# A graph network kernel: per-node norms split into five parts, attention preparation in rounds of two tiles, and the weights' scales computed inside the build

**Profiler page.** How to read it: one execution, slowest core, us unless ns; L and a number is a source line. 1 busy time by engine, 2 the same in 40 slices (tenths; PEclk the granted TensorE clock), 3 DMA queues, 4 the chain that set the end, 5 groups by cost and what they waited for, 6 DMA issues and landing times. The chain is left out here.

```text
span 1739.0 us, 62011 instructions
## 1 busy us (share of the span) xinstructions
PE 1402.9 (81%) x28544; PEld 1330.0 (76%) x28544; DVE 1189.2 (68%) x1656; ACT 900.9 (52%) x1555; POOL 23.9 (1%) x35
## 2 busy tenths in 40 slices
PE   3577776698978756779664799999978899999993
PEld 1466674698967745669664789999978899999993
DVE  7999997432236655440244998797799968788783
ACT  1588886112121221110010778878866687878871
POOL 4100000000000000000000000000000000000000
PEclk9888887798989978899955899999999999999997
DMA  3478989475759943348501223323221232323221
GB/s 91 150 230 274 277 266 263 171 244 190 240 219 350 368 172 133 133 166 291 173 0 42 83 56 90 91 63 90 60 78 52 79 91 59 94 60 90 64 60 44
DMA packets 159643, 249.91 MB, mean 144 GB/s; under 512 B 15160, under 2 KB 130357, under 8 KB 159362
## 3 DMA queue, kind: packets, MB, share of 16 engines
q1 hardware_dynamic: 158946, 244.87, 43.6%
q0 software_dynamic: 416, 0.85, 0.2%
HBM read 182.04 MB, written 63.65 MB: 141 GB/s over the span
## 5 line engine op out<-in xcount | busy, mean ns | idle before, releaser
L1748 PE MATMUL fPN<-VAL,MA 128*128 128x66 bf16 x15000 | 670.9, 196 | 37.4 <-DVE MA L1649 37.1
L1574 ACT ACTIVATE MA<-AROW,UP 128x640 bf16<-128x640 f32 x750 | 563.6, 821 | 152.1 <-PE fPN L1752 147.2
L1748 PEld LDWEIGHTS fPN<-VAL,MA 128*128 128x128 f16 x15000 | 579.5, 99 | 44.3 <-DVE MA L1649 37.4
L1752 PE MATMUL fPN<-VAL,fAC 128*128 128x132 bf16 (+1 forms) x3750 | 440.7, 227 | 0.0
L1201 PEld LDWEIGHTS PA<-HL,AB 128*128 128x128 f16 x6250 | 372.1, 100 | 48.6 <-issue 37.6
L1201 PE MATMUL PA<-HL,AB 128*128 128x128 f16 x6250 | 383.4, 223 | 26.6 <-DVE AB L1039 24.8
L1649 DVE TENSOR_TENSOR MA<-MA,fAC 128x2560 f16<-128x2560 bf16 x250 | 371.2, 1485 | 28.8 <-DMA fAC<-adj_ds_f 10.0
L1752 PEld LDWEIGHTS fPN<-VAL,fAC 128*128 128x128 f16 x3750 | 252.7, 99 | 0.0
L589 ACT ACTIVATE SG<-PW 128x400 f16<-128x400 f32 x400 | 169.2, 558 | 32.3 <-PE PW L509 32.2
L1640 DVE TENSOR_SCALAR MA<-AROW,NES 128x640 bf16<-128x640 f32 x250 | 137.1, 549 | 69.2 <-PE fPN L1752 69.1
L389 DVE TENSOR_TENSOR OH<-iota_l,KL 128x2048 f16<-128x2048 f16 x100 | 121.4, 1214 | 6.8 <-PE PW L509 5.5
(11 more groups left out here) (235 smaller groups left out, 890.9 us busy)
## 6 DMA issues: line engine op xcount, KB each, us to landing
AB<-adj_sd_f SPq DMA_DIRECT2D x100, 800.0 KB, 4.5
adj_ds_f<-SDS SPq DMA_DIRECT2D x25, 800.0 KB, 7.5
AB<-adj_ds_f SPq DMA_DIRECT2D x25, 800.0 KB, 7.7
AB<-adj_t_f SPq DMA_DIRECT2D x25, 800.0 KB, 4.5
fAC<-adj_sd_f SPq DMA_DIRECT2D x125, 160.0 KB, 2.2
fAC<-adj_ds_f SPq DMA_DIRECT2D x125, 160.0 KB, 2.2
adj_sd_f<-SG SPq DMA_DIRECT2D x12, 1600.0 KB, 7.5
adj_t_f<-SG SPq DMA_DIRECT2D x12, 1600.0 KB, 13.4
```

Of the source, the lines that this page charges most:

```text
L1574: ins = nc.scalar.activation(MA[:, k % SLOTS, h, :].bitcast(BF16), AROW[:, n % 2, h, :], ACT.Relu, bias=UP[:, w, h, k:k + 1], scale=LIFT)
L1748: nc.tensor.matmul(PN[:, bank, h * 2 * CH1:(h + 1) * 2 * CH1].rearrange("p (i n) -> p i n", i=2), MA[:, slot, h, here], pair, start=False, ...
L1752: ins = nc.tensor.matmul(PN[:, bank, 2 * SIDE:2 * SIDE + wide], AC[:, slot, here], VAL[part][:, at, SIDE:SIDE + wide], start=False, stop=F ...
```

**Timings so far.**

- median of 3 runs: 1750.06 us (1747.69 to 1751.87)
- profiled execution: 1740.78 us, of which the span is 1739.0 us
- PE busy: 1402.9 us (81%)
- DVE busy: 1189.2 us (68%)
- ACT busy: 900.9 us (52%)
- from VectorE's first instruction behind the last set's copies to the first instruction of the sweeps: 288.4 to 311.8 us
- first matmul of TYPED's preparation to the end of its two passes: 641.0 to 856.7 us
- end of the sweeps to the first instruction of the attention: 856.7 to 949.5 us
- slices 16 to 18 of 40 (652 to 783 us), PE busy tenths, granted clock tenths: 6, 7, 7 and 8, 8, 9
- slice 22 of 40 (913 to 957 us), PE busy tenths, granted clock tenths: 4 and 5

**Computes.**

```python
h = jnp.maximum(_layernorm(x, axis=-1), 0.0)
x = x + _L0_gnn_ref(h, src, dst, ...)          # relu(h@Ws1 + mean@Wn1 + b1), then the same with Ws2, Wn2
h = jnp.maximum(_layernorm(x, axis=-1), 0.0)
x = x + _L1_gnn_ref(h, edge_attr_8, edge_index, L1_gnn_W_self, L1_gnn_W_neigh)
                                               # leaky(h@Ws.T + leaky(mean@Wn.T)), divided by its length
h = jnp.maximum(_layernorm(x, axis=-1), 0.0)
x = x + _L2_gnn_ref(h, edge_index, edge_type_2, ...)
                                               # relu(sum over edges of the type's map + h@Wself.T + b)
h = jnp.maximum(_layernorm(x, axis=-1), 0.0)
x = x + _L3_gnn_ref(h, edge_index, ...)        # mean of two graph attentions
# in an attention: h = (x @ W).reshape(n, 4, 32); e_src = sum(h * a_src); e_dst = sum(h * a_dst)
# e = leaky_relu(e_src[src] + e_dst[dst]); softmax over the edges of dst; sum of h[src] * att
```

**Modification.**

- Build: the turning of five weights, their squares, column sums, square roots and scales are done at sets 32 to 62 of the build, and one of the two degree counts before the last flips. The squares go from VectorE to ScalarE, so do the copies of the turned weights.
- Sweeps: `centre` and `normalize` of a quad become five phases, each at another tile k; in TYPED the finishing of the layer before is spread over three of them. ScalarE copies the transposed tile ahead of the phases.
- Attention preparation: it moves into the block of the sweeps and goes quad by quad; both directions' features and all scores of a tile come from one matmul with 272 columns, ScalarE copies the features, and the largest feature is bounded from the weights' column norms in place of being read from all features. The scoring vectors are prepared behind the first sweep.

```diff
+    WX = sb(top, "WX", [P, len(WN) * D + 4 * HEADS])
+    W = WX[:, 0:len(WN) * D].rearrange("p (i d) -> p i d", d=D)
+    WA = WX[:, len(WN) * D:].rearrange("p (w i h) -> p w i h", w=2, i=2)
...
+                def contrast():
+                    dve.wait_ge(s["scales"], 2)
+                    nc.vector.tensor_tensor(w_of["L2_gnn_W_data"], w_of["L2_gnn_W_data"], w_of["L2_gnn_W_control"], ALU.subtract).then_inc(s["scales"], 1)
...
+                    dve.wait_ge(s["rooted"], 3)
+                    step(nc.vector.tensor_tensor(reach[:, :], roots[:, 0, :], roots[:, 1, :], ALU.add))
+                    step(nc.vector.scalar_tensor_tensor(out=reach[:, :], in0=reach[:, :], scalar=NORM_H, in1=reach2[:, :], op0=ALU.mult, op1=ALU.add))
+                    step(nc.vector.tensor_tensor(reach2[:, :], reach[:, :], reach[:, :], ALU.mult))
+                    nc.vector.reduce_sum(spans[:, 1:2], reach2[:, :], axis=AX.X).then_inc(s["scales"], 1)
...
+                def bounds():
+                    step(nc.vector.reduce_max(most[:, :], roots[:, :, :], axis=AX.X))
+                    step(nc.vector.tensor_tensor(spans[:, 3:4], most[:, 6:7], most[:, 7:8], ALU.max))
+                    step(nc.vector.tensor_tensor(feat[:, :], most[:, 9:10], most[:, 10:11], ALU.max))
...
+                    for l, i in enumerate((1, 3, 5)):
+                        nc.vector.tensor_scalar(W[:, i, :], W[:, i, :], SC[:, l, 0:1], None, ALU.mult)
+                    nc.vector.tensor_scalar(W[:, 6:8, :], W[:, 6:8, :], SC[:, 3, 0:1], None, ALU.mult)
+                    nc.vector.tensor_scalar(B[:, 2:4, :], B[:, 2:4, :], SC[:, 3, 0:1], None, ALU.mult)
...
+                    if p == 40:
+                        contrast()
+                    if p == 54:
+                        reaches()
+                    if p == 62:
+                        bounds()
...
+                    if p == SETS:
+                        degrees(0)
...
-                for d in range(2):
-                    step(nc.vector.tensor_scalar(same[:, :, :], drel[:, :, :], float(d), None, ALU.is_equal))
-                    step(nc.vector.reduce_sum(deg[:, :, d], same[:, :, :], axis=AX.X))
+                degrees(1)
                 nc.vector.tensor_copy(deg16[:, :, :].rearrange("p d i -> p i d"), deg[:, :, :]).then_inc(s["unpacked"], 1)
-                for b, i in enumerate(TURNED):
-                    dve.wait_ge(s["turned"], WTILES + b + 1)
-                    nc.vector.tensor_copy(W[:, i, :], PW[:, b % 4, 0:P]).then_inc(s["copied"], 1)
-                dve.wait_ge(s["copied"], 2 * WTILES + len(TURNED))
-                step(nc.vector.tensor_tensor(w_of["L2_gnn_W_data"], w_of["L2_gnn_W_data"], w_of["L2_gnn_W_control"], ALU.subtract))
-                nc.vector.tensor_tensor(SQ[:, :, :], W[:, 0:9, :], W[:, 0:9, :], ALU.mult).then_inc(s["scales"], 1)
-                nc.vector.tensor_tensor(b_of["L2_gnn_b_data"], b_of["L2_gnn_b_data"], b_of["L2_gnn_b_control"], ALU.subtract)
...
+                def upright():
+                    pe.wait_ge(s["inputs"], 96 + 16 * (len(WN) + len(BN) + 2))
+                    pe.wait_ge(s["copied"], 2 * WTILES)
+                    for i in range(4):
+                        ins = nc.tensor.transpose(PB[:, i * D:(i + 1) * D], W[:, TURNED[i], :], ident[:, :])
+                    ins.then_inc(s["upright"], 1)
...
+                    n = min(BANK, len(WN) * D - c * BANK)
+                    nc.tensor.matmul(PB[:, 0:n], ones[:, :], SQ[:, :, :].rearrange("p i d -> p (i d)")[:, c * BANK:c * BANK + n], start=True, stop=True).then_inc(s["totals"], 1)
...
+                    if p == 33:
+                        act.wait_ge(s["upright"], 1)
+                        nc.scalar.activation(W[:, 4:8, :], PB.rearrange("p (i d) -> p i d", d=D), ACT.Copy).then_inc(s["scales"], 1)
...
+                    if p == 42:
+                        act.wait_ge(s["scales"], 3)
+                        nc.scalar.activation(SQ[:, :, :], W[:, :, :], ACT.Square).then_inc(s["scales"], 1)
+                    if p in TOTALS:
+                        c = TOTALS.index(p)
+                        n = min(BANK, len(WN) * D - c * BANK)
+                        act.wait_ge(s["totals"], c + 1)
+                        nc.scalar.activation(roots[:, :, :].rearrange("p i d -> p (i d)")[:, c * BANK:c * BANK + n], PB[:, 0:n], ACT.Sqrt).then_inc(s["rooted"], 1)
...
+        def phases_at(k):
+
+            return [(g, p) for p in reversed(range(PHASES)) for g in range(1, QUADS) if QUAD * (g - 2) + 1 + p == k]
...
+                    def phase(l, g, p):
+
+                        t1, t2, x = quad(T1, g), quad(T2, g), quad(X, g)
+                        if l == SAGE:
+                            if p == 2:
+                                drained(l, g)
+                                nc.vector.tensor_tensor(t2, t1, own(RELU, g), ALU.add).then_inc(summed, 1)
+                            return
+                        if p == 0 and l == TYPED:
+                            leak(g)
+                        if p == 1 and l == TYPED:
+                            lengths(g)
+                        if p == 2:
+                            if l == NORMED:
+                                drained(l, g)
+                                step(nc.vector.tensor_tensor(t2, t1, own(SAGE, g), ALU.add))
+                                step(nc.vector.tensor_tensor(x, x, t2, ALU.add))
+                            if l == TYPED:
+                                unit_length(g)
+                            centre(g, T1)
+                        if p == 3:
+                            spread(l, g, T2)
+                        if p == 4:
+                            normalize(l, g, T1)
 
                     def lay_out(l, unit):
                         if unit is None:
@@ -1042,28 +1094,73 @@
...
-                        for k in range(NT):
-                            if pairs:
-                                add(k + 1)
-                            lay_out(l, unit_at(l, k + 2))
-                            if k % QUAD == 0 and k // QUAD + 1 < QUADS:
-                                normalize(l, k // QUAD + 1)
-                            if k % QUAD == 2 and k // QUAD + 2 < QUADS:
-                                centre(l, k // QUAD + 2)
+                        for k in range(-3, NT):
+                            if k >= 0:
+                                if pairs:
+                                    add(k + 1)
+                                lay_out(l, unit_at(l, k + 2))
+                            for g, p in phases_at(k):
...
+                    def join(g):
                         dve.wait_ge(rectified, g + 1)
-                        nc.vector.tensor_tensor(quad(X, g), quad(X, g), quad(T1, g), ALU.add)
+                        step(nc.vector.tensor_tensor(quad(X, g), quad(X, g), quad(E1, g), ALU.add))
+                        centre(g, E1)
+
+                    def scores(u):
+                        tiles, banks = rounds_of(u)
...
+                    join(0)
+                    join(1)
+                    for g in range(QUADS + 3):
+                        if g < QUADS:
+                            spread(LAYERS, g, E2)
+                        if g + 2 < QUADS:
+                            join(g + 2)
+                        if g < QUADS:
+                            normalize(LAYERS, g, E1)
+                        for u in (2 * g - 6, 2 * g - 5):
+                            if 0 <= u < ROUNDS:
+                                scores(u)
+                    dve.wait_ge(scored, ROUNDS)
...
+                    step(nc.vector.tensor_reduce(reach[:, 0:1], ES[:, :, 0, :, :], axis=AX.XYZ, op=ALU.max, apply_absolute_value=True))
+                    nc.vector.tensor_scalar(ES2[:, :, :, :], ES[:, :, 0, :, :], SLOPE, None, ALU.mult).then_inc(reached, 1)
...
+                    step(nc.vector.tensor_scalar(within[:, 1:2], feat[0:1, :], MILD_FEATURE, None, ALU.is_le))
...
+                def square(l, g, t1, t2):
+                    act.wait_ge(centred, (l - (l > SAGE)) * QUADS + g + 1)
+                    nc.scalar.activation(quad(t2, g), quad(t1, g), ACT.Square).then_inc(squared, 1)
+
+                def root(l, g):
+                    act.wait_ge(vars_, (l - (l > SAGE)) * QUADS + g + 1)
+                    nc.scalar.activation(std[:, quad_cols(g)], var[:, quad_cols(g)], ACT.Sqrt, bias=small[:, 0:1], scale=1.0 / D).then_inc(deviation, 1)
...
+                    for k in range(-3, NT + 1):
+                        if k >= 0:
+                            move(unit_at(l, k + 2))
+                        for g, p in phases_at(k - 1):
+                            phase(l, g, p)
+                        if k >= 0:
+                            lay_out(l, unit_at(l, k + 2))
...
+                def features(u):
+                    tiles, banks = rounds_of(u)
+                    act.wait_ge(mapped, sum(UNITS_OF) + u + 1)
+                    for w in range(2):
```

(168 more changed lines are left out.)

236 lines of the change are left out of this document (60 added, 176 removed).

**Effect.** Run time went down by 4.4%.

The changed kernel takes 1670.98 us (median, 1665.0 to 1676.97); the kernel before took 1748.88 us on the same chip. The ratio is 0.9557, with a 95% interval from 0.9516 to 0.9598. The change is faster by 4.4%.

What follows compares the result with a forecast made beforehand. The prediction split the time before the attention into stages with different limits, TYPED the largest; savings of 38 us there, 29 us in the attention preparation and 2 us in NORMED sum to 69 us, giving 1681 us, range 1664 to 1703 us.

Steps and rivals of the forecast that it cites:

- TYPED: Last sweep before the attention: first pass falls from some 140 us to about 102 us, 38 us less.
- attention preparation: Stage between the sweeps and the attention: its new end comes near 912 us, 29 us less.
- NORMED: Sweep before the attention that waits for its loads: 2 us less.
- the 25 wide matmuls: Mapping before the attention: 25 matmuls of 272 columns at the slow clock, 1.2 us each, 29 us.
- the reduction over all features: Last reduction before the attention, ending at 941.8 us: its 7.02 us go away.
- The build: Stage before the sweeps: VectorE's tail shrinks some 16 us, about 8 us moves into sets, last stores set the end; gain 0.
- The strongest way to the other side: Phases wait for ScalarE, first pass stays 140 us, build 8 us longer, preparation no shorter: 1758 us; slower by over 0.2%: 3%.

**Why the prediction was right, and where its terms were off.**

The change made the kernel 78 us faster, 1748.9 to 1671.0 us, where 69 us were forecast (1681 us, range 1664 to 1703 us). Two causes of about equal weight carry it: TensorE no longer stands still at every quad of TYPED (36.4 us), and the attention preparation is shorter by 37.8 us, 24.7 us of it by one wide matmul per tile. How near the total came is in part luck: the preparation gained 9 us more than forecast, NORMED lost 3.4 us where 2 us were to be won, and some 8 us of the difference of the medians are in no stage of the two traces.

**TYPED, the last of the four sweeps: forecast 38 us less, measured 36.4 us less (227.5 to 191.1 us).** The forecast read the first pass as 140 us for 25 tiles of which each needs 3.6 us, with TensorE idle about 6.7 us at every quad, because a quad's whole finish and norm ran between two tiles. That step was right; the copy for TensorE stood in ScalarE's queue behind a part of the norm that waited for VectorE. With the parts put together again and ScalarE's old order the kernel took 1705.9 us, 35 us more than the changed kernel, TYPED took 227.9 us again, and TensorE waited 35.1 us in six waits for ScalarE's copy of a transposed tile, against 9.4 us of waits in all in the changed kernel. The forecast did not part the two halves of the remedy. With the parts together but ScalarE's copy ahead of them the kernel took 1690.4 us: of the 35 us the order alone returns 15.5 us, and the spreading of the parts over the tiles, on top of it, the other 19.4 us; the spreading without the order was not run. TensorE then waited 18.8 us one step later, for VectorE's bias add behind the same norm. The waits differ by 26 us of the 36 us; the rest is by estimate the clock. From 660 to 680 us TensorE was granted 0.83 on average before, with 0.50 behind its idle stretch of 6.67 us, and 1.00 throughout after, and a map of 384 columns takes 1.65 us at 0.50 and 0.86 us at 1.00. The Trainium skill, "TensorE: Matmul & The Clock Gate", in the section "What's actually happening", says that the throttled state is the default and activity releases it; in this sweep the traces agree, with 0.83 before the holes were closed and 1.00 after.

**The attention preparation: forecast 29 us less, measured 37.8 us less (93.0 to 55.2 us).** This is the term that was mis-sized. The forecast priced the 25 wide matmuls at the slow clock, 1.2 us each. They took 1.0 us each in the first quad (4.00 us for four tiles), 1.1 us in the two tiles behind it, and once the clock had risen, at about 850 us, 0.59 us each at 1.00 (1.18 us for two tiles): 17.9 us in place of 29 us. The rest up to the end of the last reduction over the scores took 28 us where about 26 us had been allowed, so that this end came 45.9 us behind the sweeps in place of 55 us.

The largest single piece is the form of the mapping: with one matmul of 272 columns per tile replaced by the four of before (128, 8, 128 and 8 columns), and all else as changed, the kernel took 1695.9 us, 25 us more. The granted clock then stayed at 0.50 through the mapping, although TensorE was 9.31 us of 10 busy; in the changed kernel TensorE was about as busy before the clock rose (4.85 us of 5, then 4.22 us of 5), and the clock then stayed at 1.00 with 6.21 us of 10 busy. A tile took 1.75 us, a quad 8.62 us against 4.66 us. How much of these 4.0 us a quad is the form and how much the clock depends on which is taken first. At the same 0.50 the wide form took 5.5 us for its first quad, from start to start (841.08 to 846.62 us), so the form gives 3.1 us and the clock 0.9 us on top. The other way round, a pair of 128 and 8 columns took 0.46 us at 1.00 in the kernel before and 0.85 us at 0.50; by estimate eight pairs at 1.00 take 3.7 us in place of 6.99 us, so the clock would give 3.3 us and the form 0.7 us on top. The section "What's actually happening" of the same page of the Trainium skill does not suffice here: activity is to release the throttle, yet in the kernel before TensorE was 10.00 us of 10 busy by the profile from 900 to 930 us and stayed at 0.50.

The second piece is the reduction over all features, forecast as gone from the chain with its 7.02 us. Put back alone it cost 7.1 us (1678.1 us). With these two and the old timetable put back together the kernel took 1738.6 us, so the three (34.9, 24.9 and 7.1 us alone, 67.6 us together) add up without hiding one another. What is left is 8.8 us. In the trace with the three put back the preparation is 6.3 us shorter than before, which the norm taken quad by quad beside the mapping, in one block, may explain; but NORMED and TYPED are 6.5 and 1.8 us longer there, and this remainder was not taken apart.

**The build: forecast no gain, measured 0.9 us later.** The step, that the work taken from VectorE's tail would lengthen sets in which VectorE is the limit, and that the last stores then set the end, was right: in the changed kernel the tail ended 10 us before the sweeps began, and the DMA engines were busy until 310 us. With the weights' scales put back behind the build the kernel took 1670.5 us, no different from the changed one; the last copy ended at 288.0 us in place of 297.0 us, the tail at 309.2 us in place of 302.6 us, and the sweeps began at 311.4 in place of 312.7 us. This third of the change moves the total by nothing that the runs can tell.

**NORMED: forecast 2 us less, measured 3.4 us more.** The forecast said only that this sweep waits for its loads and put a small gain on it. It took 131.5 us both with the parts spread and with the old timetable put back, and 131.5 us with the weights' scales back behind the build, so neither is the cause; in all six variants it took 131.3 to 134.6 us, against 128.1 us before. VectorE's wait for its loads before the pair additions rose from 34.1 to 41.5 us, but the variants with 131.3 to 131.5 us waited only 36.9 to 37.3 us, so these waits do not account for it alone. The cause is left open.

**The strongest way to the other side** was a kernel of 1758 us in which every part waits for ScalarE, the build grows and the preparation gains nothing. The sets of the build did end 8.5 us later than before (297.0 us against 288.5 us), but inside the time that the tail had taken; TensorE hardly waited for the parts, with 1.0 us as the longest of the six waits for a normed quad; and the rounds of the mapping waited for VectorE's score copies, but only some 3 us in all.

**What to carry to other kernels.**

- When a pipelined loop has a periodic long job for a helper engine, look at the time from tile to tile and not at the engine's busy share: VectorE was about half idle here and ScalarE more than that, and a norm on both still held TensorE up by up to 6.7 us per quad. Put the copy that the bottleneck waits for ahead of the pieces, and cut the job so that each piece fits into one step; here the first alone gave 15.5 of 35 us, and the second on top of it 19.4 us.
- Join narrow matmuls that share the operand that TensorE loads (here the transposed features of a tile, loaded once in place of four times) into one wide one, and look at the granted clock where TensorE seems full: a stage that is 100% busy at 0.50 has up to half of its time to give.
- Work moved out of a tail into a stage in which its engine is the limit moves the end of that stage: here the tail ended 6.6 us earlier and the sets 9.0 us later.

**What the runs showed of the hardware that was not expected.**

A TensorE that is busy without a break can stay at the lower clock. In the kernel before, float32 matmuls of 128 and 8 columns alternating, with a weight load each, ran from 900 to 930 us at 10.00 us of 10 busy and a granted clock of 0.50, and the version with these four matmuls per tile did the same at 9.31 us of 10 from 846 to 886 us. With one matmul of 272 columns per tile, the first at 841.1 us, TensorE was 4.85 us of 5 busy from 841 to 846 us, the clock rose at about 850 us, and it was 1.00 from 851 us on, with 6.21 us of 10 busy from 856 to 866 us. The durations confirm it: 4.00 us for the first four tiles and 1.18 us for two later ones, and four transposes took 1.09 us throughout the version with narrow matmuls and 0.60 us in the other.

In the kernel before the clock even fell under the narrow form. It was 1.00 from 888.5 us, TensorE stood idle from 889.1 to 891.0 us, and at about 891.8 us, less than 1 us into the mapping, it fell to 0.50 and stayed there. The pairs on either side show both prices, 0.46 us from start to start (891.04 to 891.50 us) and 0.85 us (893.83 to 894.68 us):

```profile
891.04 0.49 PE L1301 MATMUL gPA<-W,HT 128*128 128x128 f32 x2 [1.98 <-DVE HT L1245]
891.50 0.53 PE L1301 MATMUL gPA<-W,HT 128*128 128x128 f32 x2
...
893.83 0.78 PE L1301 MATMUL gPA<-W,HT 128*128 128x128 f32 x2
...
894.68 0.77 PE L1301 MATMUL gPA<-W,HT 128*128 128x128 f32 x2
```

The two forms differ in the columns of a matmul and in the number of weight loads at once, and no run here changes one without the other, so which of them keeps the clock down is open.
